# Attention scores of a four-head group issued as one set after the transposes of the group before

## The diff under test

Scores of all four heads of group c+1 are issued after the last transpose of group c, with one wait. VectorE takes all four maxima after the third copy and the reciprocal. ScalarE copies the fourth transpose first, and its context copy moves between the second and the third head's exponentials.

```diff
@@ ScalarE
                 for c in range(first, end):
+                    act.wait_ge(s_pt, 4 * c + 4)
+                    act.copy(pT[:, c % 2, 3, :], ps[:, 5, :]).then_inc(s_ptc_a, 1)
                     if c + 1 < end:
                         exponentials(c + 1, 0)
                         exponentials(c + 1, 1)
-                    act.wait_ge(s_pt, 4 * c + 4)
-                    act.copy(pT[:, c % 2, 3, :], ps[:, 5, :]).then_inc(s_ptc_a, 1)
+                    context(c)
                     if c + 1 < end:
                         exponentials(c + 1, 2)
                         exponentials(c + 1, 3)
-                    context(c)
                     if c + 4 < end:
                         pair(c + 4)
@@ VectorE
                 def maximum(c, h):
-                    dve.wait_ge(s_s, 2 * c + h // 2 + 1)
+                    dve.wait_ge(s_s, c + 1)
@@
-                    if c + 1 < end:
-                        maximum(c + 1, 0)
-                        maximum(c + 1, 1)
                     if c > first:
                         divide(c - 1)
-                    copy_turned(c, 2)
                     dve.wait_ge(s_p, 4 * c + 4)
                     up_to(dve, s_rden32, c)
                     dve.reciprocal(rden[:], rsum[:, c % 2]).then_inc(s_rden, 1)
+                    copy_turned(c, 2)
                     if c + 1 < end:
-                        maximum(c + 1, 2)
-                        maximum(c + 1, 3)
+                        for h in range(4):
+                            maximum(c + 1, h)
@@ TensorE
-                def scores(c, two):
-
-                    if two == 0:
-                        pe.wait_ge(s_qk, c + 1)
-                    up_to(pe, s_p, 4 * (c - 1) + 2 * two + 2)
+                def scores(c):
+
+                    pe.wait_ge(s_qk, c + 1)
+                    up_to(pe, s_p, 4 * c)
                     for q in range(2):
-                        for h in (2 * two, 2 * two + 1):
+                        for h in range(4):
@@
-                for two in range(2):
-                    scores(first, two)
+                scores(first)
@@
                     turn(c, 1)
                     if c % HT == 1 and c - HT > first:
                         project(c // HT - 1)
-                    if c + 1 < end:
-                        scores(c + 1, 0)
                     if c > first:
                         row_sums(c - 1)
                     turn(c, 2)
                     turn(c, 3)
                     if c + 1 < end:
-                        scores(c + 1, 1)
+                        scores(c + 1)
                     if c + 4 < end:
                         pair(c + 4, 0)
                     values(c)
```

## The computation

```python
qkv = t @ in_w.T                        # tokens x 576, heads of 16
s = einsum('bqhd,bkhd->bhqk', q, k) * scale
attn = softmax(s, axis=-1)
ctx = einsum('bhqk,bkhd->bqhd', attn, v)
x = x + ctx @ out_w.T + out_b
```

## The kernel as it stood

| what | value |
|---|---|
| median of three runs | 782.32 us |
| profiled execution, its own time | 777.5 us |
| its span | 775.7 us |
| busy over the span: PE, DVE, ACT | 86%, 57%, 38% |
| second attention (601 to 688 us): mean of one exponential, L635 | 479 ns |
| the same: mean of the context copy, L627 | 394 ns |
| the same: mean of the queries-and-keys copy, L621 | 602 ns |
| the same: idle of ACT before L635 | 29.0 us, all for DVE nmx L851 |
| 646 to 658 us: busy PE, DVE, ACT of 12 us | 12.00, 6.93, 8.62 us |
| 670 to 682 us: busy PE, DVE, ACT of 12 us | 10.50, 8.53, 8.66 us |

### Profiler output for the unedited kernel

One profiled execution on the slowest core, in us unless ns is written; L12 is line 12 of the kernel. 1 busy time (PEld: TensorE's weight loads), 2 busy tenths in 40 slices (PEclk: granted clock), 3 DMA queues, 4 the chain that ended last, 5 costly groups with the idle time before them and its releaser, 6 DMA issues.

```text
span 775.7 us, 9556 instructions
## 1 busy us (share of the span) xinstructions
PE 669.5 (86%) x3295; PEld 417.1 (54%) x3296; DVE 445.0 (57%) x834; ACT 296.3 (38%) x676; POOL 213.3 (28%) x164
## 2 busy tenths in 40 slices
PE   5677887869778589999899999999999999982696
PEld 2222322223222476767648677667678677662695
DVE  5478999998999666666513421010025665753364
ACT  2664454355222117575531321211213766640111
POOL 2016967958766330000001000000000000003254
PEclk9956999998999679999999989999999999996698
DMA  6020110200100070000079102020000000001453
GB/s 178 0 62 3 27 30 11 52 0 14 47 0 1 0 201 0 2 1 2 2 207 326 51 0 67 1 66 1 0 1 1 1 1 2 1 1 51 116 161 106
DMA packets 17509, 34.81 MB, mean 45 GB/s; under 512 B 3957, under 2 KB 12106, under 8 KB 17162
## 3 DMA queue, kind: packets, MB, share of 16 engines
q1 hardware_dynamic: 15850, 30.41, 14.2%
q0 software_dynamic: 1616, 3.84, 1.4%
HBM read 25.68 MB, written 8.37 MB: 44 GB/s over the span
## 4 chain that ended last, share of the span: by engine, by line
PE 60%; DVE 19%; issue 8%; ACT 6%; POOL 5%; DMA 1%; DVEq 0%; POOLq 0%; ACTq 0%
PE ps L1349 13%; PE ps L1365 10%; DVE hst L796 6%; DVE ps L792 5%; PE ps L1228 5%; PE ps L1241 5%; PE ps L1253 4%; PE ps L1266 3%; ACT prob L635 3%; PE ps L1473 2%; POOL hC L430 2%; PE ps L1288 2%; PE ps L1492 2%; PE ps L1134 1%; PE ps L1168 1%
## 5 line engine op out<-in xcount | busy, mean ns | idle before, releaser
L430 POOL TENSOR_TENSOR hC<-hst,Crep 128x1024 f32<-128x1024 f32 x48 | 113.3, 2363 | 75.9 <-DVE hst L796 70.7
L796 DVE TENSOR_TENSOR_SCAN hst<-dA,ps 128x512 f32<-128x512 f32 x96 | 117.2, 1221 | 7.3 <-ACT dA L583 1.5
L635 ACT ACTIVATE prob<-ps,nmx 128x256 f32<-128x256 f32 x192 | 88.6, 477 | 63.4 <-DVE nmx L851 63.4
L1168 PE MATMUL ps<-hC,gsum 128*96 128x512 f32 x192 | 100.4, 608 | 1.5 <-POOL hC L430 1.5
L417 POOL TENSOR_TENSOR rstd<-vare,neghalf 128x2 f32<-128x2 f32 x28 | 20.1, 719 | 249.2 <-DVE vare L704 227.7
L583 ACT ACTIVATE dA<-ps,negA 128x1020 f32<-128x1020 f32 x48 | 53.3, 1110 | 90.5 <-PE ps L1151 81.2
L1349 PE MATMUL ps<-xT,ew 97*128 97x512 f32 x192 | 83.9, 592 | 0.0
L666 ACT ACTIVATE hid<-ps 128x512 f32<-128x512 f32 x60 | 35.5, 597 | 115.9 <-PE ps L1349 115.9
L966 DVE SCALAR_TENSOR_TENSOR xres<-ps,comb,xres 128x192 f32<-128x192 f32 x32 | 11.9, 413 | 112.9 <-PE ps L1365 112.9
L856 DVE COPY pT<-ps 128x512 f32<-128x512 f32 x72 | 47.5, 686 | 42.8 <-PE ps L1253 42.8
L792 DVE TENSOR_TENSOR ps<-ps,Brep 128x512 f32<-128x512 f32 x96 | 65.0, 677 | 6.5 <-PE ps L1162 6.5
(11 more groups left out here) (214 smaller groups left out, 973.4 us busy)
## 6 DMA issues: line engine op xcount, KB each, us to landing
fw<-in_fw SPq DMA_DIRECT2D x2, 2688.0 KB, 20.2
sorted_rows<-in_blank_rows SPq DMA_DIRECT2D x1, 4427.5 KB, 36.4
ew<-in_ew SPq DMA_DIRECT2D x4, 672.0 KB, 6.2
d_stk<-d_parts SPq DMA_DIRECT2D x36, 64.0 KB, 2.0
u_stk<-u_parts SPq DMA_DIRECT2D x36, 64.0 KB, 2.0
ew<-in_ew SPq DMA_DIRECT2D x4, 576.0 KB, 7.6
xr<-sorted_rows SPq DMA_DIRECT2D x23, 96.5 KB, 2.0
xs<-sorted_rows SPq DMA_DIRECT2D x23, 96.0 KB, 2.1
```

The source lines that it names most:

```text
L430: pool.tensor_tensor(in_scan_order(hC[:, i % NH], k), as_scanned(hst[:, i % NH], k), as_scanned(Crep[:, k % 2], k), ALU.mult).then_inc(s_h ...
L635: ins = act.activation(prob[:, h, q, :], ps[:, h, q * SEQ:(q + 1) * SEQ], ACT.Exp, bias=nmx[:, h, q:q + 1], accum_out=rsum[:, c % 2, q, h: ...
L796: dve.tensor_tensor_scan(hst[:, i % NH, half], dA[:, i % 2, 2 * hf:2 * hf + 2].rearrange("p b t -> p (b t)"), ps[:, 4 + hf, :], 0.0, ALU.m ...
L1168: pe.matmul(ps[0:DI, hf, :], gsum[:, i % NG, :], hC[:, i % NH, hf * HALF:(hf + 1) * HALF], start=False, stop=(i == NBLK - 1), skip_group_c ...
```

## A guess before measuring

TensorE set the pace before; now its wait for ScalarE's exponentials and queries-and-keys copy was to outweigh the saved work. Losses of 2.1 + 3.0 + 0.5 + 2 = 7.6 us per attention, 15 for two, gave 797 us, range 788 to 804.

## Timing with the edit

Run time went up by 1.3%.

The changed kernel took 793.25 us in the median of four runs (788.08 to 795.88), against 782.41 us in the median of four runs of the kernel before (782.01 to 782.82). The ratio is 1.013, 95% interval 1.0079 to 1.0182: slower by 1.3%.

The account below looks back on a forecast made before the run.

Parts of the forecast that it names:

- The set of four heads costs what two cost: Score matmuls on TensorE: sixteen issued together took 1.16 us, eight 1.13; about 1.06 us less per group, up to 23 us.
- The next scores come 8.25 us after the last: Groups making queries and keys: 1.9 + 3.6 + 0.45 + 0.6 + 0.15 + 0.55 + 1.0 = 8.25 us between score sets.
- the context copy: ScalarE's copy standing between a group's eight exponentials: put at 0.4 us, entered as 0.45 in the 8.25 us sum.
- Signal and copy of queries and keys together: Terms behind a group's exponentials, before the row sums: 0.6 us for the copy, about 0.15 for the signal.
- Against 7.9 before: Old spacing of second score sets, 7.9 us (662.26 to 670.12); 0.35 us lost in six groups of each attention.
- A group with a projection takes 11.1 us against 9.7: Two groups per attention: 8.25 + 2.1 (projection) + 0.75 = 11.1 us against 9.7 or less, 1.5 us lost each.
- Groups without queries and keys lose 0.2 to 0.3: Groups that make no queries and keys were to lose 0.2 to 0.3 us; 0.5 us per attention in the sum.
- The end of an attention loses 2 us: At an attention's end all four heads' exponentials lie after the last scores, costing about 2 us.
- Sum 15 us: Total loss over both attentions: 2.1 + 3.0 + 0.5 + 2 = 7.6 us per attention, 15 us for two.
- The strongest way to the other side: Queries-and-keys copy comes in time, groups stay bound by TensorE's reduced work, about 6.9 us each: 768 us; faster given 0.06.

## Looking back

### Why the prediction was right, and where its sizes were off

The forecast was 797 us (788 to 804) and slower; the kernel took 793.25 us against 782.41. **The main cause:** all eight exponentials of a group now follow one set of scores, ScalarE copies queries and keys out of PSUM bank 6 only behind them, and TensorE's row sums and projection, which write that bank and stand ahead of two transposes and the next scores, wait for it 16 times 1.45 us, 23.2 us in all. That is more than the 19.6 us by which TensorE's busy time in the two attentions fell, and with the smaller waits (for the addition behind a projection 3.0 us) the attentions became 11.45 us longer; most groups went from 7.64 to 8.08 us. With that copy moved ahead of the last head's exponentials, and nothing else changed, the kernel took 780.82 us. With 0.87 us of TensorE work added sixteen times to the changed kernel, the attentions took 0.2 us more in all, so TensorE's own work does not set the pace in these groups.

- *The set of four heads costs what two cost, so about 1.06 us of TensorE goes per group, 23 us in all.* Right in the group: sixteen matmuls took 1.15 us where eight took 1.13. Over both attentions TensorE's busy time fell by 19.6 us. The trace agrees with the Trainium skill, "TensorEngine Tiling (Array Packing)", section "Key Properties": tiles operate independently, so heads at different groups of 32 rows run side by side.
- *The next scores come 8.25 us after the last.* Measured 8.08. The term that was off is the context copy: 0.45 was set down and 0.25 measured (it starts at 311.71 and the next exponential at 311.96, while the copy itself shows 0.38 us). Signal and copy of queries and keys together took 0.79 against 0.75.
- *Against 7.9 before.* The step was mis-sized: eight of these twelve groups took 7.64 us and lost 0.44 us, not 0.35. The other four took 7.85 to 7.90 us and lost about 0.2. The group read, 662.26 to 670.12, is one of them: it follows a projection of the second attention, where VectorE's normalization work gets in between. The twelve lost 4.3 us together, and 12 times 0.35 is 4.2; that this agrees is luck, as a group after that was taken too long and a group before that was taken too long cancel.
- *A group with a projection takes 11.1 us against 9.7, because the row sums also wait for the addition.* Measured 11.01 against 9.73, with a wait of 0.74 us behind the projection: 1.28 us each.
- *Groups without queries and keys lose 0.2 to 0.3.* Measured 6.61 against 6.48, 0.13 us lost, and 8.75 against 8.44 with a projection, 0.31 us.
- *The end of an attention loses 2 us.* This term was most off. From the last scores to the last projection went 14.18 us against 13.15 in the first attention and 10.58 against 10.00 in the second, so 1.03 and 0.58 us. Before, TensorE did not start on these last transposes as soon as the exponentials allowed: it stood for the fourth copy (0.75 us, and 1.21 in the second attention) and then did the values. The first group also gained 0.23 us, which was left out.
- *Sum 15 us.* The attentions lost 11.45 us by the traces and the medians differ by 10.8; the ends (2.4 us less than forecast for both), the projections (0.9 us less) and the gain of the two first groups (0.5 us) make up the difference.
- *The strongest way to the other side, the copy in time and groups of 6.9 us, 768 us.* It did not come with this change. A kernel of that kind did: with the single set at the earlier place and ScalarE's fourth copy one head earlier, groups took 6.89 us and the kernel 772.28 us.

How the order of a list makes such a wait can be read in the Trainium skill too: "PSUM — Partial Sum Buffer", section "Engine vs sequencer instructions", calls ScalarE's queue strictly first in, first out. The trace agrees: the input of the copy of queries and keys was ready at 312.2 us, when the key matmuls ended, and it ran at 313.76 us, behind the exponentials.

### What to carry to other kernels

Merging work on a busy engine pays only if the engine may then run ahead; before placing the merged piece, add up what the other engines do between it and the next thing that this engine waits for, copies that merely free a buffer included. Look for a shared buffer whose reader stands last in another engine's list: here the place of one 0.6 us copy in that list decided between 793 and 781 us. Read the length of a steady group from several groups, since the neighbour of a special one is not typical.

### What the runs showed of the hardware that was not expected

With the four heads' scores merged into one set at the earlier place and nothing else moved, TensorE waited 1.83 us for the fourth copy in five groups. Behind the first of these waits (it ended at 367.72 us) the granted clock fell to 0.50, and two groups took 1.6 us longer; behind the other four it stayed at 1.00. The first and the fourth (it ended at 677.94 us) are alike: in the 6 us up to the end of the wait the clock was 1.00 and TensorE was busy for 4.17 us in both (windows below; columns: window, us, busy of PE, PEld, DVE, ACT, POOL, granted clock, DMA share, GB/s). So the wait does not decide it by itself, and what does stays open. In the same run the clock also fell behind a wait of 2.25 us, to 0.50 at 694 to 696 us. In the changed kernel, with waits of 1.45 us in 16 groups and TensorE 81% busy over the attentions, it stayed at 1.00 there.

```profile
361.72:367.72 6.00, 4.17 (x40) 3.31 (x39) 4.57 (x9) 3.67 (x14) 0.40 (x1) 1.00 0.00 0
671.94:677.94 6.00, 4.17 (x41) 3.31 (x40) 4.57 (x9) 3.67 (x14) 0.40 (x1) 1.00 0.00 0
```

Two executions of nearly the same program had their low-clock stretch at different times in the part ahead of the attentions (0.50 at 30 to 40 us in one, full clock up to 35 us in the other). The first attention began at 290.02 us in one and 293.55 us in the other, with no change to the code ahead of it.
